# A two-layer graph attention kernel: ScalarE fetches one 128-row tile of every sixteenth chunk, eight rows per step

## The diff under test

In the chunks 16, 32, ..., 192 of each layer (12 of 202) GpSimd leaves out slot 6. ScalarE fetches that tile: in each of the 16 steps ahead it loads eight row numbers into registers and issues eight DMAs of one row each, at the end of its step; in the chunk's own step it copies the 128 rows from `landed_act` into the ring. ScalarE's exponential of the factor moves from behind the other activations of a step to the opening of the following step (its lag grows by one). Semaphores for the SyncE rows are now shared by the layers, and ScalarE's loop body holds 16 steps. In layer 1 ScalarE's first edge loads come behind the store of the table `htab`.

```diff
+WIDE = 2 * UNROLL
+SECOND = [k for k in range(WIDE, NCH - 2, WIDE)]
+RPS = P // WIDE
...
-def run_steps(eng, lags, step, ahead=0):
+def run_steps(eng, lags, step, ahead=0, body=UNROLL):
...
-    loops = (NCH - HEAD - ahead) // UNROLL
+    loops = (NCH - HEAD - ahead) // body
+    per = body // UNROLL
...
+    with eng.Fori(HEAD // UNROLL, HEAD // UNROLL + loops * per, per) as m:
+        for b in range(per):
+            for u in range(UNROLL):
+                if per == 1:
+                    step(m, u)
+                else:
+                    step(m + b, u, b)
...
+        landed_act = sb("landed_act", [P, XW])
+        src_act = sb("src_act", [1, HW], i32)
...
                     for s in whole_slots(k // UNROLL, k)[:SPC - aided(k)]:
+                        if k in SECOND and s == SPC - 2:
+                            continue
...
-                                             ).then_inc(L[f"z_loaded_{k % NZ}"], 16)
+                                             ).then_inc(L[f"z_loaded_{k % NZ}"], 32 if k in SECOND and s == 0 else 16)
...
+            def list_act(k, half):
+                act.dma_start(src_act[:, :], src[ds(k * CH + 3 * P + half * HW, HW)].rearrange("(a e) -> a e", a=1)).then_inc(s_act_list, 16)
+
+            def keep_act(L, m, u, b, zz, w, freed):
+                k = m * UNROLL + u
+                if u == 0 and (b == 0 if not isinstance(m, int) else k in SECOND):
+                    act.wait_ge(L["act_rows"], m * (8 * P))
+                    act.wait_ge(freed, k - NZ + 1)
+                    act.activation(zz[0][:, SPC - 2, 0:w], landed_act[:, 0:w], ACT.Copy).then_inc(s_act_kept, 2)
+
+            def fetch_act(L, m, u, b, tab, w):
+                b = m % 2 if isinstance(m, int) else b
+                k = (m - b + 2) * UNROLL
+                if isinstance(m, int) and k not in SECOND:
+                    return
+                if u == 0:
+                    act.wait_ge(s_act_list, (2 * L["second_so_far"] + m) * 16 + 16)
+                    if b == 0 and late(m, m):
+                        act.wait_ge(s_act_kept, 2 * L["second_so_far"] + m)
+                apart(act)
+                _, at_ = nc.values_load_multi_w_load_instructions(
+                    src_act[0:1, u * RPS:(u + 1) * RPS], engines=[act.engine], min_val=0, max_val=N - 1,
+                    skip_runtime_bounds_check_because="src holds node numbers")
+                for p in range(RPS):
+                    row = b * HW + u * RPS + p
+                    act.dma_start(landed_act[row:row + 1, 0:w], tab[ds(at_[p], 1), :]).then_inc(L["act_rows"], 16)
+                if u == UNROLL - 1:
+                    if b == 0:
+                        list_act(k, 1)
+                    elif not isinstance(m, int) or k + WIDE in SECOND:
+                        list_act(k + WIDE, 0)
...
-            def step0(m, u):
+            def step0(m, u, b=0):
                 L = layers[0]
                 keep_rows(L, m, u, z0, XW, L["sum_done"])
+                exp_fac(L, m, u, 4)
...
-                exp_fac(L, m, u, 3)
                 load_flags(L, m, u, 0)
+                keep_act(L, m, u, b, z0, XW, L["sum_done"])
+                fetch_act(L, m, u, b, xtab, XW)
...
-            run_steps(act, 6, step0)
+            act.wait_ge(s_xtd, 32)
+            list_act(SECOND[0], 0)
+            run_steps(act, 6, step0, ahead=WIDE, body=WIDE)
...
-            def step1(m, u):
+            def step1(m, u, b=0):
                 L = layers[1]
 
                 keep_rows(L, m, u, z1, D, s_sum_h_eh)
+                exp_fac(L, m, u, 3)
...
-                exp_fac(L, m, u, 2)
                 load_edges(m, u, -2)
+                keep_act(L, m, u, b, z1, D, s_sum_h_eh)
+                fetch_act(L, m, u, b, htab, D)
 
             act.wait_ge(s_sdst_edge, NCH * SPC)
+            act.wait_ge(layers[0]["h_stored"], 16 * NG)
+            list_act(SECOND[0], 0)
...
-            run_steps(act, 5, step1, ahead=3)
+            run_steps(act, 5, step1, ahead=WIDE, body=WIDE)
...
             def rows_landed(L, m, k, z8, n8):
 
+                if z8 == 0 and late(m, n8 - 1):
+                    dve.wait_ge(s_act_kept, 2 * L["second_so_far"] + n8 - 1)
```

More of the change, by code:

```diff
@@ L53, in late @@
     return not isinstance(m, int) or count > 0
-def run_steps(eng, lags, step, ahead=0):
+def run_steps(eng, lags, step, ahead=0, body=UNROLL):
     total = NCH + lags
-    loops = (NCH - HEAD - ahead) // UNROLL
+    loops = (NCH - HEAD - ahead) // body
+    per = body // UNROLL
     for s in range(HEAD):
         step(s // UNROLL, s % UNROLL)
[L62 to L65, removed]
+    with eng.Fori(HEAD // UNROLL, HEAD // UNROLL + loops * per, per) as m:
[5 more added lines that the diff above has]
+                    step(m + b, u, b)
+    for s in range(HEAD + loops * body, total):
         step(s // UNROLL, s % UNROLL)
@@ L137, in gnn_kernel @@
         iota = sb("iota", [P, P])
-        iota_i = sb("iota_i", [P, P], i32)
         ones = sb("ones", [1, P])
@@ L234, in gnn_kernel @@
         dT = carve(T)
+        iota_i = carve(P, i32)
         rows_src = hh[:, :, :].rearrange("p a b -> p (a b)")[:, NT * XW:NT * XW + BLK * P].bitcast(i32).rearrange(
@@ L288, in gnn_kernel @@
             "fwd_done", "max_done", "drop_ready", "bnd_done", "fac_product", "fac_ready",
-            "onehot_ready", "sum_done", "acc_done", "merged_0", "merged", "n_product", "sum_ready", "rows_done",
-            "dve_epi", "centred", "squared", "var_ready", "std_ready", "join_product", "join_done", "join_ready", "join_exp", "rows_low", "rows_high", "rows_kept", "row_list")
-        own = (("xn_ready", "prodT", "prodTs", "w2_product", "x1_ready", "x1_kept", "x1T", "x1Ts", "h_product", "hl_product",
+            "onehot_ready", "sum_done", "acc_done", "n_product", "sum_ready", "rows_done",
+            "dve_epi", "centred", "squared", "var_ready", "std_ready", "join_product", "join_done", "join_ready", "join_exp", "rows_low", "rows_high", "act_rows")
+        own = (("merged_0", "merged", "xn_ready", "prodT", "prodTs", "w2_product", "x1_ready", "x1_kept", "x1T", "x1Ts", "h_product", "hl_product",
                 "h_ready", "hl_ready", "h_stored", "layer_done"),
@@ L295, in gnn_kernel @@
             layers.append({n: sem(f"{n}{L}") for n in both_layers + own[L]})
+            layers[L]["aided_so_far"] = L * len(AIDED)
+            layers[L]["second_so_far"] = L * len(SECOND)
+        s_rows_kept = sem("rows_kept")
+        s_row_list = sem("row_list")
+        s_act_kept = sem("act_rows_kept")
+        s_act_list = sem("act_row_list")
         s_sdst_edge = sem("sdst_of_edges")
@@ L408, in list_rows @@
                 sp.dma_start(src_row[:, :],
-                             src[ds(i * (NZ * CH) + first, P)].rearrange("(a e) -> a e", a=1)).then_inc(L["row_list"], 16)
+                             src[ds(i * (NZ * CH) + first, P)].rearrange("(a e) -> a e", a=1)).then_inc(s_row_list, 16)
             def fetch_rows(L, tab, w, i):
-                sp.wait_ge(L["row_list"], i * 16 + 16)
+                sp.wait_ge(s_row_list, (L["aided_so_far"] + i) * 16 + 16)
                 for half, done in enumerate(("rows_low", "rows_high")):
                     if not isinstance(i, int):
-                        sp.wait_ge(L["rows_kept"], 2 * i + half - 1)
+                        sp.wait_ge(s_rows_kept, 2 * (L["aided_so_far"] + i) + half - 1)
                     apart(sp)
@@ L603, in keep_rows @@
                         act.activation(zz[NZ - 1][half * HW:(half + 1) * HW, SPC - 1, 0:w], landed[half * HW:(half + 1) * HW, 0:w],
-                                       ACT.Copy).then_inc(L["rows_kept"], 1)
-            def step0(m, u):
+                                       ACT.Copy).then_inc(s_rows_kept, 1)
+            def list_act(k, half):
[28 more added lines that the diff above has]
+            def step0(m, u, b=0):
                 L = layers[0]
                 keep_rows(L, m, u, z0, XW, L["sum_done"])
+                exp_fac(L, m, u, 4)
                 k, _, _, s2, n2 = lagged(m, u, 4)
@@ L1052, in rows_landed @@
                     if late(m, n8):
-                        dve.wait_ge(L["rows_kept"], 2 * n8)
+                        dve.wait_ge(s_rows_kept, 2 * (L["aided_so_far"] + n8))
             def scans(L, m, u, lag, scores, forward):
```

## The computation

```python
# layer 0 (64 features per node)
e = leaky_relu((s_src[src] + s_dst[dst] + bias) * scaling, 0.2)
exp_e = exp(e - segment_max(e, dst)[dst])
alpha = exp_e / (segment_sum(exp_e, dst)[dst] + 1e-9)
h_neigh = segment_sum((x @ W1.T + b1)[src] * alpha[:, None], dst)
h_out = leaky_relu(x + h_neigh + (x * h_neigh) @ W2.T + b2, 0.2)
x = layernorm(x + h_out)
# layer 1 (edge_attr has 64 features per edge)
h = x @ W_fc.T
eh = edge_attr @ W_fcr.T
alpha = segment_softmax(eh, dst)              # per feature
agg = segment_sum(alpha * (h[src] + eh), dst)
h_new = where(deg > 0, agg + h @ loop_W, h)
x = layernorm(x + relu(h_new))
```

## The kernel as it stood

| what | value |
|---|---|
| time, median of 3 (range) | 4178.31 us (4173.71 to 4178.34) |
| the profiled execution's own time | 4175.72 us, span 4173.8 us |
| busy share of the span: PE, DVE, ACT, POOL | 72%, 58%, 15%, 73% |
| chain that ended last, by engine | POOL 66%, issue 23%, DVE 6% |
| TensorE's granted clock, 600 to 1900 us (layer 0) | 1.00 of full speed |
| TensorE's granted clock, 2200 to 3900 us (layer 1) | 0.67 of full speed |

### Profiler output for the unedited kernel

How to read it: one execution, slowest core, us unless ns; L and a number is a source line. 1 busy time by engine, 2 the same in 40 slices (tenths; PEclk the granted TensorE clock), 3 DMA queues, 4 the chain that set the end, 5 groups by cost and what they waited for, 6 DMA issues and landing times.

```text
span 4173.8 us, 81166 instructions
## 1 busy us (share of the span) xinstructions
PE 2996.9 (72%) x15531; PEld 2711.2 (65%) x15532; DVE 2438.7 (58%) x5312; ACT 631.9 (15%) x1593; POOL 3060.7 (73%) x3244
## 2 busy tenths in 40 slices
PE   3766666666666666666678777778887777888885
PEld 3666665666666666666666666667766666767765
DVE  6665555555555555555765555555555555555555
ACT  1110110110010010010131111111111111111111
POOL 6777777777777777777457777777777777777774
PEclk9999999999999999999976766666666767666666
DMA  5222222222222222222033323233233223323321
GB/s 144 44 43 43 42 43 42 42 43 43 42 43 43 41 43 43 42 43 42 17 75 67 70 66 69 67 68 70 66 68 70 66 66 69 69 66 69 70 63 24
DMA packets 413834, 234.25 MB, mean 56 GB/s; under 512 B 303447, under 2 KB 361604, under 8 KB 412901
## 3 DMA queue, kind: packets, MB, share of 16 engines
q0 software_dynamic: 101632, 105.79, 14.0%
q10 hardware_dynamic: 280118, 107.61, 10.0%
q1 hardware_dynamic: 31406, 15.06, 1.4%
HBM read 222.86 MB, written 5.30 MB: 55 GB/s over the span
## 4 chain that ended last, share of the span: by engine, by line
POOL 66%; issue 23%; DVE 6%; DVEq 2%; PE 1%; DMA 1%; ACT 0%; SPq 0%; ACTq 0%; POOLq 0%
POOL zring L478 65%; DVEq L338 1%; DVE ps L1062 1%; DVE arena L1064 1%; DVE arena L1346 0%; DVE ps L1123 0%; PE ps L774 0%; DVE arena L1128 0%; PE ps L833 0%; DMA wl<-in_L_gnn_W_att_b_dram 0%; DMA negd<-arena 0%; DVE small L1231 0%; DMA hh<-in_edge_type_dram 0%; DVE small L1218 0%; DVE accB L1094 0%
## 5 line engine op out<-in xcount | busy, mean ns | idle before, releaser
L478 POOL DMA_INDIRECT zring<-htab,srcT x1588 | 1502.8, 946 | 504.6 <-issue 483.9
L478 POOL DMA_INDIRECT zring<-xtab,srcT x1524 | 1439.4, 944 | 464.8 <-issue 464.2
L774 PE MATMUL ps<-arena,big 128*128 128x32 f32 x3232 | 606.2, 356 | 223.2 <-DVE accB L1094 123.6
L774 PEld LDWEIGHTS ps<-arena,big 128*128 128x128 f32 x3232 | 585.0, 280 | 260.5 <-issue 260.5
L794 PE MATMUL ps<-ident,arena 128*128 128x128 f32 x1616 | 419.0, 441 | 439.3 <-ACT arena L621 439.3
L794 PEld LDWEIGHTS ps<-ident,arena 128*128 128x128 f32 x1616 | 359.7, 327 | 466.1 <-ACT arena L621 397.3
L774 PE MATMUL ps<-arena,zring 128*65 128x32 f32 x3232 | 395.5, 297 | 231.5 <-DVE accB L1094 141.5
L1062 DVE TENSOR_TENSOR_SCAN ps<-neg,arena,ps 128x512 f32<-128x512 bf16 x402 | 517.8, 1288 | 66.1 <-issue 40.0
L774 PEld LDWEIGHTS ps<-arena,zring 128*65 128x65 f32 x3232 | 370.6, 229 | 247.0 <-issue 247.0
L1064 DVE TENSOR_TENSOR_SCAN arena<-neg,ps 128x512 f32<-128x512 bf16 x404 | 493.0, 1220 | 13.9
L758 PEld LDWEIGHTS ps<-drop,pick 128*128 128x128 f32 x1616 | 368.9, 297 | 170.0 <-issue 170.0
(11 more groups left out here) (180 smaller groups left out, 2806.3 us busy)
## 6 DMA issues: line engine op xcount, KB each, us to landing
neg<-negd ACTq DMA_DIRECT2D x808, 64.0 KB
landed<-xtab SPq DMA_DIRECT2D x3072, 0.3 KB
landed<-htab SPq DMA_DIRECT2D x3072, 0.2 KB
big<-in_edge_attr_dram ACTq DMA_DIRECT2D x202, 128.0 KB
arena<-in_edge_attr_dram ACTq DMA_DIRECT2D x200, 128.0 KB
zring<-htab,srcT POOLq DMA_INDIRECT x1588
zring<-xtab,srcT POOLq DMA_INDIRECT x1524, 2.4
big<-sdd SPq DMA_DIRECT2D x1, 3136.0 KB, 11.9
```

Source lines behind the costliest of these rows:

```text
L478: g.indirect_dma_start(zz[k % NZ][0:rows_, s, 0:w], None, tab[:, :], bass.IndirectOffsetOnAxis(ap=srcT[0:rows_, k * SPC + s:k * SPC + s + ...
L774: last = pe.matmul(bank(5 + s % 2, 0, NW)[0:rows_, :], lhs[b][:, s, 0:rows_], oh[s2][:, s, 0:NW], start=s < 2, stop=s >= SPC - 2)
```

## Timing with the edit

The kernel now needs 1.6% more time.

| | before | after |
|---|---|---|
| time, median | 4177.28 us | 4242.41 us (4232.67 to 4255.47) |
| ratio, 95% interval | | 1.016 (1.0148 to 1.0172) |
| profiled execution's span | 4173.8 us | 4238.8 us |
| layer 0: first to last gather from `xtab` | 1902.9 us | 1892.3 us |
| layer 1: first to last sum `h + eh` on VectorE | 1958.2 us | 2031.1 us |

The change costs 65 us, 1.6%. Layer 0 became 10.6 us shorter (102.0 to 2004.9 before, 103.7 to 1996.0 after), layer 1 72.9 us longer (2142.5 to 4100.7 before, 2132.6 to 4163.7 after).

What follows compares the result with a forecast made beforehand. GpSimd's indirect DMAs were taken to bound both layers, with a ScalarE loop slightly overtaking them in layer 1 after the change. Losing 35 us there and gaining 15 us in layer 0 gave 4178 + 20 = 4198; predicted 4196 us, 4147 to 4245.

Steps and rivals of the forecast that it cites:

- GpSimd bounds both layers before the change: Both layers: GpSimd's indirect DMAs run nearly back to back, 1.26 us each in layer 1, 1.25 in layer 0; 9.8 to 9.9 us a step.
- Layer 0 gains twelve indirect DMAs, 15 us: Layer 0: GpSimd issues 12 fewer DMAs of 1.25 us, saving 15 us, since ScalarE has room for the fetch there.
- The fetch costs ScalarE 4.1 us a step: ScalarE's step: eight row fetches, register loads included, estimated at 4.1 us from SyncE's 0.52 us a row.
- The moved exponential closes a loop of one step in layer 1: Layer 1: edge copy, loads, fetch, exponential, TensorE's products, next edge copy take 10.2 us at the lower clock, some 9.0 at full.
- two thirds of the steps run at the lower clock: Layer 1, TensorE: the granted 0.67 was read as two thirds of the time at the lower clock, giving a 9.9 us mean.
- The mean step of layer 1 is 10.0 us and costs 0.2 us more than before, 35 us in all: Layer 1: the loop, 10.0 us with copies of fetched rows, slightly exceeds GpSimd's 9.8 us; about 192 steps lose 35 us.
- The way to the other side: Layer 1: fetch under 3.9 us or full-clock steps catching up within the eight-chunk ring leave GpSimd the bound, 4150 us; faster 0.32.

## Review

### Why the prediction was right in its direction and too low in its size

The forecast was 4196 us; measured were 4242.41 us against 4177.28 us, a loss of 65 us and not of 18 us.

The main cause of the loss is a loop of waits in layer 1 that the change closes through ScalarE. ScalarE copies the edges, issues its loads, fetches eight rows and only then takes the factor's exponential; TensorE's products of the factor wait for that exponential, its product for the edges follows, and ScalarE's next copy of the edges waits for that product. The loop takes longer than GpSimd's pace. With the exponential put back ahead of the loads and the fetch, and nothing else, the kernel took 4176.6 us, 66 us less than changed. With the whole fetch moved ahead of the copy of the edges, where it lies beside TensorE's products, it took 4151.5 us, 91 us less.

- **GpSimd bounds both layers before the change: right.** VectorE waited for gathered rows in 165 of some 172 steps between 2200 and 3900 us (464.8 us), and a step took 9.86 us there, which is 7.875 DMAs at 1.251 us from start to start. (The prediction's 1.26 us holds 21 us of idle time ahead of the layer's first DMA.) With the fetch left out of layer 1 the kernel took 4166.6 us.
- **Layer 0 gains twelve indirect DMAs, 15 us: right, a little high.** Its gathers took 10.6 us less, and the kernel with layer 0's fetch alone was 11.6 us faster than before. A DMA took 1.252 us there in place of 1.249 us, which over 1512 of them gives back 4 us; why was not shown.
- **The fetch costs ScalarE 4.1 us a step: right.** From the end of the edge loads to the end of the last issue it took 4.2 us.
- **The moved exponential closes a loop of one step in layer 1, 9.0 us at TensorE's full clock and 10.2 us at the lower: right, and the main cause of the loss.** Measured were 9.0 and 10.4 us. That two thirds of the steps run at the lower clock was read from a mean of the whole stretch, and its agreement is partly luck: the product for the edges took the longer 2.1 us in 34% of the steps before the change and in 62% after it.
- **The mean step of layer 1 is 10.0 us and costs 0.2 us more than before, 35 us in all: wrong, and this term made the prediction miss.** (192 x 0.2 is 38.) Measured over 192 steps were 10.26 us against 9.78 us before, 0.48 us more or 92 us. Some of it came back at the end of the layer, where the last five steps took 6.5 us each against 10.2 us before, since GpSimd had run ahead; from VectorE's first sum to its last the layer took 72.9 us longer. The ordinary fourteen of sixteen steps took 9.92 us, a little under the forecast. The term left out the turns of the engines' loops, where each goes back to the head of its code: VectorE loses 3.2 us every 8 steps and ScalarE 2.4 us every 16. So one step of sixteen took 12.1 us and one 13.3 us, which is (2.2 + 3.3) / 16 = 0.34 us a step or about 66 us in the 192 steps. The kernel before has VectorE's stall as well (3.77 us of idle time), but there the ring of eight chunks went on filling and VectorE caught up in the next step: after 12.5 and 12.5 us came steps of 7.4 and 7.9 us. A loop that is itself the bound catches nothing up: after its long steps it took 10.2 us. With VectorE's loop unrolled to 16 steps the first long step fell to 10.1 us and the kernel to 4220.8 us, 21.6 us less. ScalarE's turns were not tried alone, so their part is argued from the trace.
- **The way to the other side (the ring lets fast steps catch up, 4150 us): it did not happen.** The ring hid the lag from GpSimd, which issued 80 DMAs in each 100 us until about 3100 us, as before, and 74 to 78 from there on: it only delayed its wait. It saves nothing of the pace where the engines behind it are slower in the mean.

The Trainium skill, "Runtime: NRT & Kernel Launch", section "Instruction fetch mechanics", says that a taken branch whose target lies outside the window of instructions on hand stalls the engine for a fetch. The 2.4 us behind ScalarE's loop line and VectorE's 3.2 us once a turn agree with it; no run here shows the fetch itself.

Beyond the main cause there was a second, smaller one that the prediction did not name. With the exponential put back, layer 1 still did not gain from the twelve DMAs saved: the kernel stayed 25 us above the one with the fetch moved ahead. There ScalarE's copy of the turned exponentials stood behind the fetch and VectorE's product waited for it, 477.9 us in 1700 us; TensorE waited 544.1 us for VectorE. This wait is the larger in the profile of the changed kernel as well (567.3 us against the 139.2 us of TensorE for the exponential), yet undoing the small one gave 66 us.

TensorE's clock belongs to the loss. The mean granted clock of 2200 to 3900 us was 0.67 before and 0.60 after, and the loop is 1.4 us longer where the product for the edges takes 2.1 us in place of 1.1 us. It did so in 62 to 65% of the steps in the three kernels in which this loop sets the pace (the changed one, the one in which GpSimd gathers the tiles of layer 1 as well, the one with VectorE's longer loop), and in 30 to 37% before the change, without the fetch in layer 1, with half the rows, and with all eight rows fetched ahead of the copy; with the exponential put back it was 15%. So the lower clock goes with this loop and not with the rows. At 34% of long products I estimate ordinary steps of 0.34 x 10.4 + 0.66 x 9.0 = 9.5 us, under GpSimd's 9.8 us; how the loop brings the lower clock about was not shown.

### What to carry to other kernels

Work added to an engine that is 15% busy is free only at a place of its step where it would wait anyway: follow the waits through the engine to itself and ask whether the work stands between a result that another engine needs and that engine's answer. The same eight fetches cost 65 us net at the end of the step and gave 27 us in front of the copy that waits for TensorE. When a loop of waits comes within a few per cent of the pace of the bound, add every rare stall to it (here the turns of two engines' loops, 0.34 us a step), since the buffers between it and the engine that set the pace no longer repay them.

### What the runs showed that I had not expected

The profile's granted clock of layer 0 can't be read as the speed of its matmuls. (In layer 1 it can be checked against the product for the edges, which took either 1.1 or 2.1 us.) Two kernels with the same layer 0 showed 1.00 and 0.50 between 100 and 1900 us, with the same busy time. Windows by stage (us, busy time and instructions of PE, PEld, DVE, ACT, POOL, then granted clock, DMA share, GB/s), the changed kernel and the one with four rows a step:

```profile
100.00:1900.00 1800.00, 1204.44 (x6693) 1156.79 (x6691) 1049.24 (x2801) 181.87 (x615) 1361.59 (x1438) 1.00 0.21 43
```
```profile
100.00:1900.00 1800.00, 1204.44 (x6693) 1156.87 (x6694) 1048.10 (x2800) 181.89 (x615) 1361.67 (x1438) 0.50 0.23 43
```

The sums' matmuls of that stretch took 297 ns in both. So the mean clock of whole runs says nothing here on why one is slower: it was 0.804 in the profiled run of the changed kernel and 0.559 in another run of it, 0.4% apart in time. Why the record differs was not found out.
